# VectorE's work for the next chunk, the products and the next image's statistics spread over more steps of a pass

**Profile.** How to read it: one execution, slowest core, us unless ns; L and a number is a source line. 1 busy time by engine, 2 the same in 40 slices (tenths; PEclk the granted TensorE clock), 3 DMA queues, 4 the chain that set the end, 5 groups by cost and what they waited for, 6 DMA issues and landing times.

```text
span 1967.2 us, 39601 instructions
## 1 busy us (share of the span) xinstructions
PE 1762.6 (90%) x14208; PEld 1472.1 (75%) x14208; DVE 1231.1 (63%) x2833; ACT 874.1 (44%) x1954; POOL 638.7 (32%) x683
## 2 busy tenths in 40 slices
PE   0398999999898999989999898999989999999997
PEld 0396877878777787877878787787877878788865
DVE  7757567574765757466574756757476574757563
ACT  2214536254352635436264443625535263444555
POOL 2324334152432414234141432414233241433221
PEclk9899999999999999999999999999999999999989
DMA  6121223323223332222324222332322323222232
GB/s 120 24 49 46 59 56 79 67 62 70 57 59 59 81 72 57 64 52 72 61 70 82 49 54 57 77 71 62 67 51 66 61 72 80 52 53 51 66 73 68
DMA packets 219803, 125.30 MB, mean 64 GB/s; under 512 B 118744, under 2 KB 217432, under 8 KB 217432
## 3 DMA queue, kind: packets, MB, share of 16 engines
q1 hardware_dynamic: 219608, 122.76, 28.5%
HBM read 23.59 MB, written 18.87 MB: 22 GB/s over the span
## 4 chain that ended last, share of the span: by engine, by line
PE 46%; issue 21%; POOL 15%; DVE 9%; ACT 5%; DMA 1%; SPq 0%; POOLq 0%; DVEq 0%; ACTq 0%
PE conv_ps L805 19%; POOL yg L412 9%; PE dw_ps L893 8%; PE inv_ps L828 6%; PE two_ps L818 3%; POOL x_lo L396 3%; PE two_ps L855 3%; DVE st L604 2%; PE inv_ps L855 2%; ACT yg L478 2%; PE two_ps L868 2%; ACT z L473 2%; PE inv_ps L878 2%; POOL xt L387 2%; ACT pix L483 1%
## 5 line engine op out<-in xcount | busy, mean ns | idle before, releaser
L805 PE MATMUL conv_ps<-x_hi,taps_lo 128*128 128x288 f32 x1728 | 571.6, 331 | 0.0
L805 PE MATMUL conv_ps<-x_hi,taps_hi 128*128 128x288 f32 x1728 | 542.1, 314 | 21.1 <-DVE taps_lo L763 21.1
L805 PE MATMUL conv_ps<-x_lo,taps_hi 128*128 128x288 f32 x1728 | 549.4, 318 | 0.0
L412 POOL TENSOR_TENSOR yg<-yg,fft_col 80x576 f32<-80x576 f32 x256 | 300.4, 1173 | 553.3 <-ACT yg L478 553.1
L473 ACT ACTIVATE z<-inv_ps 64x288 f32<-64x288 f32 (+2 forms) x768 | 302.8, 394 | 216.5 <-PE inv_ps L878 202.0
L709 DVE COPY z<-inv_ps 64x288 f32<-64x288 f32 (+2 forms) x768 | 331.0, 431 | 82.8 <-PE inv_ps L878 66.6
L805 PEld LDWEIGHTS conv_ps<-x_hi,taps_hi 128*128 128x128 f32 x1728 | 334.5, 194 | 53.6 <-issue 27.2
L805 PEld LDWEIGHTS conv_ps<-x_hi,taps_lo 128*128 128x128 f32 x1728 | 333.3, 193 | 31.4 <-issue 24.2
L805 PEld LDWEIGHTS conv_ps<-x_lo,taps_hi 128*128 128x128 f32 x1728 | 333.8, 193 | 26.4 <-issue 24.5
L699 DVE TENSOR_TENSOR yg<-two_ps,fft_col 80x288 f32<-80x288 f32 x512 | 208.9, 448 | 188.8 <-PE two_ps L868 187.6
L396 POOL TENSOR_TENSOR x_lo<-xt,x_hi 128x288 fp32r<-128x288 f32 x192 | 153.6, 800 | 434.4 <-ACT x_hi L444 434.4
(11 more groups left out here) (108 smaller groups left out, 1829.0 us busy)
## 6 DMA issues: line engine op xcount, KB each, us to landing
zside<-z SPq DMA_DIRECT2D x768, 78.0 KB, 2.8
x<-in_x_dram SPq DMA_DIRECT2D x64, 288.0 KB, 5.7
xb<-x SPq DMA_DIRECT2D x256, 72.0 KB, 2.1
out_dram<-xb SPq DMA_DIRECT2D x64, 288.0 KB, 4.3
dw<-in_dw_taps_dram SPq DMA_DIRECT2D x4, 1024.0 KB, 15.1
wout<-in_w_out_dram SPq DMA_DIRECT2D x8, 4.0 KB, 1.9
zside<-in_c_grid_dram SPq DMA_DIRECT2D x1, 121.5 KB, 2.2
xb<-in_l_weight_dram SPq DMA_DIRECT2D x4, 12.0 KB, 1.7
```

What stands on the lines that cost most here:

```text
L412: pool.tensor_tensor(spectrum[0:NFR, m % YRING], spectrum[0:NFR, m % YRING], fft2_col[0:NFR, GC * m:GC * (m + 1)].unsqueeze(2).broadcast_t ...
L805: done = mm(conv_ps[a % CONV_BANKS][:, 0:CN], taps[:, j, dx, :], data[:, j, :, dx:dx + W], start=(i == 0), stop=(i == MACS - 1))
```

**Starting point.**

- time, median of 3 runs: 1973.57 us (1971.85 to 1974.59)
- profiled execution: 1969.43 us, span 1967.2 us, granted TensorE clock 0.971
- busy: TensorE, VectorE, ScalarE, GpSimd: 1762.6, 1231.1, 874.1, 638.7 us
- 69 to 182 us (first pass): TensorE busy: 90.72 of 113 us, granted clock 0.91
- 182 to 1865 us (steady passes): TensorE busy: 1586.35 of 1683 us, granted clock 0.98
- 1865 to 1967 us (after the last convolution): TensorE busy: 83.90 of 102 us, granted clock 0.90

**Reference program.**

```python
x = x + L0(gn(x))   # 9x9 convolution, 32 -> 32 channels, with Gaussian kernels made from the weights
x = x + L1(gn(x))

def L1(x):
    x = conv1x1(x, w_in, b_in)                       # 32 -> 64 channels
    f = rfft2(patches_8x8(x)) * fft1
    f2 = gelu(real and imaginary parts of f) * fft2
    x = unpatch(irfft2(f2))
    x = gelu(depthwise_7x7(x, w_dw) + b_dw)
    return conv1x1(x, w_out, b_out)                  # 64 -> 32 channels
```

**Change tried.** The work done is the same; its place changes. `normalise` of a chunk stays in the step in which the releasing part finishes, behind the products instead of ahead of them; GpSimd's first two differences (`mix_inner`) come two steps later, `lean` one step later, and the first transform of a chunk three steps later. All other transforms come one step after the part finished (`SPLIT`). Each product of parts 0 to 3 of a chunk is added in two halves, the second a step later. The group mean, variance and normalisation of the next image's statistics move back: the mean matmul from step 15 to 17, the variance matmul from 18 to 19, VectorE's use of the mean from 16 to 18, and VectorE's use of GpSimd's power from step 20 to 21. The load of the second image waits for the Gaussians and no longer for the finished taps.

```diff
+FINISH = {a: n for n in range(STEPS) for a in finished(n)}
+SPLIT = []
+for _a in range(ACCS):
+    SPLIT.append(min(STEPS - 1, max([FINISH[_a] + (1 if (_a + AHEAD) % PARTS else 3), *SPLIT[-1:]])))
...
+        def target(it, a, prep):
+            if a + AHEAD < ACCS:
+                return [(it, a + AHEAD)]
+            return [(it + 1, a + AHEAD - ACCS)] if prep else []
         def ahead(it, n, conv, prep):
...
+            return [t for a in range(ACCS) if conv and SPLIT[a] == n for t in target(it, a, prep)]
+        def new_chunks(it, n, conv, prep):
+            return [(i, t // PARTS) for a in range(ACCS) if conv and FINISH[a] == n for i, t in target(it, a, prep) if t % PARTS == 0]
...
-            sp.wait_ge(taps_ready, PARTS)
+            sp.wait_ge(gauss_ready, 1)
...
+            def mix_inner(i, s):
+                d = input_blocks()
+                pool.wait_ge(xn_ready, CHUNKS * i + s + 1)
+                pool.wait_ge(bordered, BORDERS * i + (1 if s == 0 else BORDERS))
+                if s or not isinstance(i, int) or i > 0:
+                    pool.wait_ge(xt_dve, DVE_PARTS * (CHUNKS * i + s))
+                pool.tensor_tensor(mix[:, 2], d[4], d[2], ALU.subtract).then_inc(mixed, 1)
+                pool.tensor_tensor(mix[:, 3], d[3], d[1], ALU.subtract).then_inc(mixed, 1)
...
+                    for i, s in new_chunks(it, n - 2, conv, prep):
+                        mix_inner(i, s)
                     for i, a in ahead(it, n, conv, prep):
                         transform(i, a)
                         split_low(i, a)
...
-            def add_product(it, parity, a):
+            def add_product(it, parity, a, half):
...
                 if j == 0:
-                    for e in range(M4):
+                    for e in (2 * half, 2 * half + 1):
...
                 if j == 1:
                     twice = product.unsqueeze(2).broadcast_to([P, CP, 2, W])
-                    v.tensor_tensor(halves[:, 0], halves[:, 0], twice, ALU.add).then_inc(x1_ready, 1)
-                    v.tensor_tensor(halves[:, 1], halves[:, 1], twice, ALU.subtract).then_inc(x1_ready, 1)
+                    mine = halves[:, half]
+                    v.tensor_tensor(mine, mine, twice, ALU.subtract if half else ALU.add).then_inc(x1_ready, 1)
                 if j in (2, 3):
-                    for e in range(M4):
+                    for e in (2 * half, 2 * half + 1):
...
-                    if prep and n == STATS_STEP + 3:
+                    if prep and n == STATS_STEP + 5:
                         group_var(gn1, 0, it + 1, gmean1, diff1, var1)
                     if prep and n == STATS_STEP + 7:
                         group_eps(gn1, 0, it + 1, gvar1, veps1)
+                    if prep and n == STATS_STEP + 8:
                         group_norm(gn1, it + 1, rstd1, norm1)
                         dve.wait_ge(norm1, it + 2)
+                    for a in (finished(n - 1) if conv and n else ()):
+                        add_product(it, parity, a, 1)
                     for i, a in ahead(it, n, conv, prep):
-                        if a % PARTS == 0:
-                            normalise(i, parity if i is it else 1 - parity, a // PARTS)
-                            lean(i, a // PARTS)
                         if a % PARTS >= POOL_PARTS:
                             transform(i, a)
+                    for i, s in new_chunks(it, n - 1, conv, prep):
+                        lean(i, s)
                     for a in (finished(n) if conv else ()):
-                        add_product(it, parity, a)
+                        add_product(it, parity, a, 0)
+                    for i, s in new_chunks(it, n, conv, prep):
+                        normalise(i, parity if i is it else 1 - parity, s)
...
-                    if prep and n == STATS_STEP + 2:
+                    if prep and n == STATS_STEP + 4:
                         group_mean(gn1[:, 0:1], 0, mean1, it + 2, gmean1)
-                    if prep and n == STATS_STEP + 5:
+                    if prep and n == STATS_STEP + 6:
                         group_mean(gn1[:, 4:5], 1, var1, it + 2, gvar1)
```

More of the change, by code:

```diff
@@ L86, in finished @@
     return range(CONV_TO[n] // MACS, CONV_TO[n + 1] // MACS)
-assert PARTS * (CHUNKS - 1) - AHEAD in [a for n in range(STATS_STEP + 7) for a in finished(n)]
-assert ACCS - AHEAD in [a for n in range(STATS_STEP + 7, STEPS) for a in finished(n)]
+FINISH = {a: n for n in range(STEPS) for a in finished(n)}
+SPLIT = []
+for _a in range(ACCS):
+    SPLIT.append(min(STEPS - 1, max([FINISH[_a] + (1 if (_a + AHEAD) % PARTS else 3), *SPLIT[-1:]])))
+assert PARTS * (CHUNKS - 1) - AHEAD in [a for n in range(STATS_STEP + 8) for a in finished(n)]
+assert ACCS - 1 in finished(STEPS - 1)
+assert ACCS - AHEAD in [a for n in range(STATS_STEP + 8, STEPS) for a in finished(n)]
 GN_EPS = 1e-5
@@ L373, in transform @@
                 d = input_blocks()
[L374 to L381, removed]
+                near, far = (mix[:, e] for e in range(2))
                 if j < POOL_PARTS:
@@ L422, in _ @@
             inverse_std(gn1, veps1, rstd1, 0)
+            mix_inner(0, 0)
             for a in range(AHEAD):
@@ L640, in transform @@
                 v.scalar_tensor_tensor(xt[:, a % 2, :, :], left, scale, right, ALU.mult, ALU.add).then_inc(xt_dve, 1)
-            def add_product(it, parity, a):
+            def add_product(it, parity, a, half):
                 s, j = divmod(a, PARTS)
-                dve.wait_ge(conv_done, ACCS * it + a + 1)
+                if half == 0:
+                    dve.wait_ge(conv_done, ACCS * it + a + 1)
                 product = conv_ps[a % CONV_BANKS][:, 0:CN].rearrange("p (k w) -> p k w", w=W)
@@ L649, in add_product @@
                 halves = mine.rearrange("p (k e o) w -> p o k e w", e=2, o=2)
-                if j:
+                if j and half == 0:
                     dve.wait_ge(x1_ready, added(it, a - 1))
                 if j == 0:
-                    for e in range(M4):
+                    for e in (2 * half, 2 * half + 1):
                         v.scalar_tensor_tensor(every[:, :, e], product, l0_bias_col[:, :], every[:, :, e],
@@ L657, in add_product @@
                     twice = product.unsqueeze(2).broadcast_to([P, CP, 2, W])
-                    v.tensor_tensor(halves[:, 0], halves[:, 0], twice, ALU.add).then_inc(x1_ready, 1)
-                    v.tensor_tensor(halves[:, 1], halves[:, 1], twice, ALU.subtract).then_inc(x1_ready, 1)
+                    mine = halves[:, half]
+                    v.tensor_tensor(mine, mine, twice, ALU.subtract if half else ALU.add).then_inc(x1_ready, 1)
                 if j in (2, 3):
-                    for e in range(M4):
+                    for e in (2 * half, 2 * half + 1):
                         v.scalar_tensor_tensor(every[:, :, e], product, (0.5 if j == 2 else -0.5) ** e, every[:, :, e],
                                                ALU.mult, ALU.add).then_inc(x1_ready, 1)
-                if j == 4:
+                if j == 4 and half == 0:
                     v.tensor_tensor(every[:, :, 0], every[:, :, 0], product, ALU.add).then_inc(x1_ready, 1)
-                if j == 5:
+                if j == 5 and half == 0:
                     v.tensor_tensor(every[:, :, 3], every[:, :, 3], product, ALU.add).then_inc(x1_ready, 1)
```

**Estimate beforehand.** TensorE was taken to set the time, losing it only where it waits for VectorE. 5.2 us x 14 = 73 us plus 6 us in the first pass made 79 us, less a little for colliding splits: 1898 us, range 1866 to 1936.

**Outcome.** Faster: a run takes 6.0% less time than it did.

The changed kernel takes 1853.66 us (median of four, 1852.82 to 1857.71) against 1974.08 us before: a ratio of 0.9396, 95% interval 0.9379 to 0.9412.

A forecast was written before the change was run, and what follows sets the result against it.

The forecast's parts named there:

- the wait of 3.7 us for the next image's statistics: Window steps: TensorE stands 3.7 us before the group-mean matmul because VectorE reaches the aggregation late; about 2.7 us was expected to remain.
- VectorE's wait for GpSimd's power: Later steps: VectorE waits 2.06 us for GpSimd's power, one part of TensorE's some 3.5 us of waits a pass.
- the step in which a chunk is normalised, leaned and added to at once: Later steps: the next image's chunk work falls in one step, the other part of the some 3.5 us a pass.
- the gain of the window steps: Window steps: VectorE's idle of 1.20 us and smaller gaps close, so the last patch copy ends about 2.1 us earlier.
- a stall of 2.7 us: Window steps: VectorE still has the lean ahead of the patch copy the last window unit needs, leaving about 2.7 us.
- The other risk that the forecast named: Patch copies: the lean in front could stall TensorE 2 us longer per pass, 28 us more, giving 2002 us.
- The later steps: TensorE's waits for the scaled spectrum and the GELU, some 3.5 us a pass over 14 passes; 3.1 us counted gone.
- The first pass: TensorE waits 12.0 us for the second image's statistics; its load begins earlier, so half, 6 us, should go.

**Why the forecast named the places and missed the size.**

A pass is one turn of the step loop. In its window steps TensorE works through nine window units (0 to 8), whose results VectorE copies to `patches`; behind the last copy comes the first DFT, and later the depthwise matmuls.

**What made the kernel faster.** TensorE stands far less behind VectorE's bursts, and no longer runs at half its clock after standing. Of the 115.5 us that the span lost, 81.7 were idle time of TensorE and 33.8 busy time, with the same matmuls. Each of the 14 passes with a next image became 7.8 us shorter (117.13 to 109.33), which is 109 of the 115.5 us; the first pass gave 7.4 us. VectorE's busy time stayed at 1231 us.

**The places were right.** The forecast named three: the wait of 3.7 us for the next image's statistics, VectorE's wait for GpSimd's power, and the step in which a chunk is normalised, leaned and added to at once. All three shortened, and nothing else of that size did. With the statistics moved back alone the kernel took 1906.42 us, with the spread and the early load but the statistics left in place 1883.74 us, with all 1853.66 us.

**The step that failed: the gain of the window steps, put at 2.1 us a pass, measured 4.50.** The 2.4 us that are missing make 34 us in 14 passes, most of the shortfall.

- *The clock was left out.* The forecast said that TensorE loses time only where it waits. Behind the 3.7 us wait TensorE's granted clock was 0.66 over 5 us, that is 1.2 GHz for 3.4 of them. With TensorE kept busy through the wait by matmuls that nobody reads, the mean matmul came at the same moment, the clock stayed at 1.00, and the first DFT came 2.06 us earlier (16.55 instead of 18.61 us after the first window unit). So about 2 of the 4.5 us are clock, and the rest, 2.4 us, is close to the 2.1 us forecast. The profile before had the sign of it: a granted clock of 0.98 over 1683 us, some 34 us lost by that rounded figure. In the changed kernel the clock is 1.00 throughout the steady passes. The Trainium skill, "TensorE: Matmul & The Clock Gate", section "HAM oscillation", describes a kernel whose matmul bursts each restart at the lower clock after a wait. The trace agrees that it recurs, here once a pass, but the work resumed at the full clock, which fell some 1.5 us later (1087.77 and 1089.25 us in the pass shown).
- *A dependence was read wrongly.* The forecast had the last window unit wait for a patch copy that stands behind the lean (VectorE's two sums and differences of a chunk's rows), and kept a stall of 2.7 us there. That unit needs only the copies of units 0 to 4, and the one of unit 4 stands ahead of the last statistics. TensorE has no wait at a window unit in the changed kernel's steady passes; it waits 1.5 us once, at the first DFT, for the last copy. So the stall was put in the wrong place; it did not enter the sum, which went by the end of the last copy. Where the lean was put back in front of the last statistics, a wait at a window unit did come back, of 0.5 us. The other risk that the forecast named, a stall at the patch copies 2 us longer per pass than before, did not come either.

**Order and place overlap.** In the window steps the postponed mean alone brought the first DFT from 18.61 to 14.84 us after the first window unit, and the spread alone to 14.83; both together to 14.11. Either takes the long wait apart, and with it the slow clock, so that their gains don't add.

**The later steps.** The forecast took 3.1 us for VectorE's wait for GpSimd's power and for the crowded step together. Measured are 1.38 us up to the first depthwise matmul and 2.69 up to the last DFT, less 0.79 given back behind it: 3.28 us. That this comes so close is partly luck. Of the 2.69, 2.2 us are the step itself (31.45 to 29.22 in passes with no slow stretch there) and the rest is a slow stretch that 4 of 13 passes had there; neither that nor the loss behind the last DFT was in the forecast.

**What had no share.** The split of the products: with whole products the kernel took 1850.20 us, and a pass was 0.47 us shorter, all of it behind the depthwise matmuls. The relief of the crowded step stayed with whole products, and with the statistics put back; so by elimination it comes from the chunk's preparation, which was not put back as a whole by itself. The lean and GpSimd's differences, put back alone, took 0.5 of the 2.2 us.

**The lean became shorter by itself.** Its two instructions took 0.81 us instead of 1.43, since GpSimd's two differences no longer run beside them; with both put back next to the normalise they took 1.42 us again, GpSimd's 0.90 and 1.01 us instead of 0.80, and a pass 1.25 us more. The Trainium skill, "SBUF — State Buffer", section "Who interferes with whom", says that a VectorE instruction with two SBUF inputs contends with a GpSimd instruction that reads SBUF; the trace agrees, on both engines. VectorE's busy time did not fall by it: over the whole run the leans took 29.9 us less, but the normalise of the first chunks 10.5 and the transforms 19.9 us more, at places where they run beside GpSimd's multiplication of the spectrum.

**The first pass.** Forecast 6 us, half of TensorE's 12.0 us wait for the second image's statistics; the wait fell by 8.2 us, and the first window unit came 7.4 us earlier. With the load put back behind the taps 4.95 us of it were lost, and the kernel took 1859.27 us.

**What to carry to other kernels.**

In this kernel a wait of the engine that bounds it cost its idle time and, for TensorE, what it ran slowly afterwards: read the granted clock of the few microseconds behind a wait before sizing what its removal is worth. Where several waits follow in a loop, taking away one can hand the slow stretch to the next: with the longest wait filled, a pass kept 1.14 of the 2.06 us. A tiny matmul that waits in TensorE's order holds back all independent work behind it, here for 3.7 us a pass; put it, or the work that feeds it, so that its input is ready when TensorE comes by.

**What was not expected of the hardware.**

- The slow stretch moved. With TensorE busy through the first wait of each pass, the window steps gained 2.06 us and the pass only 1.14: a stretch at 1.2 GHz with a cost of 1.5 us appeared in a later step of every pass from the third on. Before, such a later one came in 4 of the 13 passes; with the statistics moved back alone, in 6.
- The length of the wait alone does not decide it. After a wait of 3.7 us a slow stretch came in all 13 steady passes; with the wait at 1.6 us, once the chunk work was spread, in 1 of 13. Yet with the 3.7 us filled, a slow stretch followed a wait of 1.3 us at a DFT in 8 of 13, and with the statistics moved back alone no wait in front of the slow stretches was longer than 1.2 us. What decides it these runs don't show.
- The normalise of the first chunk took 0.83 us before and 1.59 in the changed kernel. GpSimd's multiplication of the spectrum runs beside it in both; the instruction that starts second is the longer one. Before, the multiplication started 0.42 us behind the normalise and took 1.40 us; in the changed kernel it started 0.22 us ahead and took 1.14. That the order of the starts is the cause is read from the two traces and was not tested by a run of its own.

```profile
1135.51 0.83 DVE L620 TENSOR_SCALAR xn<-x,gn 128x1248 f32<-128x1248 f32 x1
```

```profile
1135.93 1.40 POOL L412 TENSOR_TENSOR yg<-yg,fft_col 80x576 f32<-80x576 f32 x1 [2.70 <-ACT yg L478]
```

```profile
1063.19 1.59 DVE L637 TENSOR_SCALAR xn<-x,gn 128x1248 f32<-128x1248 f32 x1
```

```profile
1062.97 1.14 POOL L426 TENSOR_TENSOR yg<-yg,fft_col 80x576 f32<-80x576 f32 x1 [1.17 <-ACT yg L495]
```
